# Rotary attention of a twelve-part decoder: projections from rounded halves, with most weights split in the power attention before it

### What is the reference?

```python
h  = layernorm(x)                                     # 128 x 256
q  = (h @ wq).reshape(128, 16, 128)                   # 16 heads
k  = (h @ wk).reshape(128, 4, 128);  v  = (h @ wv).reshape(128, 4, 128)
kc = (c @ wk_ctx).reshape(...);      vc = (c @ wv_ctx).reshape(...)
q, k, kc = rms_norm(q) * qn, rms_norm(k) * kn, rms_norm(kc) * kn
q, k = rope(q), rope(k)                               # x*cos + rotate_half(x)*sin
K, V = concat(kc, k), concat(vc, v)                   # 256 keys, causal on the last 128
x = x + softmax(q @ K.T / sqrt(128) + mask) @ V @ wo  # 4 query heads share a key head
```

### Which lines change?

Each projection is made from rounded halves: high(x) with high(w), high(x) with low(w), low(x) with high(w), two products of 512 columns each, six a piece in place of two float32 products. A class `RotaryInputs` makes the halves. Those of kc, vc, k and q0 are made within the power attention, by one rounding on ScalarE (steps 6 to 13) and one subtraction on GpSimd (steps 7 to 14), in places of the arena that are free by then; so are the context's halves, after its turning. Those of v, q1, q2 and q3 are made within the rotary attention. The pieces go by kind, both sequences in turn, one a step in steps 0 to 15, the context's first; the layer norm moves to step 3 on TensorE and ScalarE, without its warming matmuls. Units alternate between the sequences and begin at step 9. ScalarE, no longer VectorE, copies the turned pieces; VectorE, no longer GpSimd, inverts the sums, and GpSimd scales one step later. The load of the next part's weights waits for six pieces.

```diff
         self.const = self.sb("const_sb", [P, dram["const"].shape[1]])
+        self.rotary_early = self.rounded("rotary_early", *ROTARY_EARLY)
+        self.rotary_keys = self.rounded("rotary_keys", *ROTARY_KEYS)
         self.arena = self.sb("arena", [P, ARENA])
...
+    def rounded(self, name, at, size):
+        with self.nc.sbuf_tensor(f"{name}_offset", [P, at], F32), self.nc.sbuf_tensor(name, [P, size], F32) as tile:
+            return tile
...
+ROTARY_EARLY = (4704, 6144)
+ROTARY_KEYS = (22000, 2048)
...
-def normalise(core, s, tokens=None, before_low=None):
+def normalise(core, s, tokens=None, before_low=None, banks=(0, 1), warm=True):
...
-        keep_clock(core)
+        if warm:
+            keep_clock(core)
...
     block = core.sublayer()
+    ahead = core.rotary = RotaryInputs(core)
...
+            if step >= 7 and step - 7 < 2 * ahead.EARLY:
+                ahead.rest(pool, step - 7)
...
+            if step == HQ:
+                ahead.turn_context(pe)
...
+            if step >= 6 and step - 6 < 2 * ahead.EARLY:
+                if step == 6:
+                    act.wait_ge(core.weights_loaded["L1x"], 16)
+                    act.wait_ge(qk_low_done, 3)
+                ahead.round(act, step - 6)
...
+            if step == HQ + 1:
+                ahead.rest_context(dve)
...
+class RotaryInputs:
+    KINDS = ("kc", "vc", "k", "q0", "v", "q1", "q2", "q3")
+    EARLY = 4
+    SLOT = 2 * KD * 512
+    def __init__(self, core):
+        self.core, self.nc = core, core.nc
+        w = core.weights("L1x")
+        by_row = lambda a: a.rearrange("p (k n) -> p k n", k=KD)
+        self.weights = [by_row(w["q"])[:, :, 512 * int(n[1]):512 * int(n[1]) + 512] if n[0] == "q" else by_row(w[n])
+                        for n in self.KINDS]
+        late = core.carver(core.exact_parts, KD * 2 * N, EXACT_SIZE)
+        slots = [core.rotary_early[:, 0:self.SLOT], core.rotary_early[:, self.SLOT:2 * self.SLOT], core.rotary_keys[:, :],
+                 core.rotary_early[:, 2 * self.SLOT:3 * self.SLOT]] + [late(self.SLOT) for _ in self.KINDS[self.EARLY:]]
+        self.high = [by_row(a[:, 0:KD * 512]) for a in slots]
+        self.low = [by_row(a[:, KD * 512:2 * KD * 512]) for a in slots]
+        context = core.carver(core.exact_parts, EXACT_SIZE - KD * 2 * N, EXACT_SIZE)
+        self.ch, self.cl = context(KD, N), context(KD, N)
+        self.bank = core.bank[0][:, :]
+        names = ("rounded", "split", "context_turned", "context_copied", "context_high", "context_done")
+        self.rounded, self.split, self.turned, self.copied, self.ch_done, self.cl_done = (
+            core.sem(f"rotary_{n}") for n in names)
+    def round(self, act, n):
+        j, k = divmod(n, KD)
+        self.nc.scalar.activation(exact(self.high[j][:, k, :]), self.weights[j][:, k, :], ACT.Copy).then_inc(self.rounded, 1)
+    def rest(self, pool, n):
+        j, k = divmod(n, KD)
+        pool.wait_ge(self.rounded, n + 1)
+        self.nc.gpsimd.tensor_tensor(exact(self.low[j][:, k, :]), self.weights[j][:, k, :], self.high[j][:, k, :],
+                                     ALU.subtract).then_inc(self.split, 1)
+    def turn_context(self, pe):
+        core = self.core
+        for k in range(KD):
+            for b in range(B):
+                last = self.nc.tensor.transpose(self.bank[:, k * N + b * P:k * N + (b + 1) * P],
+                                                core.ctx_sb[:, b, k * P:(k + 1) * P], core.ident)
+        last.then_inc(self.turned, 1)
+    def round_context(self, act):
+        act.wait_ge(self.turned, 1)
+        self.nc.scalar.activation(exact(self.ch.rearrange("p k n -> p (k n)")), self.bank, ACT.Copy).then_inc(self.ch_done, 1)
+        self.nc.scalar.activation(self.core.ctxT.rearrange("p k b t -> p (k b t)"), self.bank, ACT.Copy).then_inc(self.copied, 1)
+    def rest_context(self, dve):
+        dve.wait_ge(self.copied, 1)
+        self.nc.vector.tensor_tensor(exact(self.cl.rearrange("p k n -> p (k n)")), self.bank, self.ch.rearrange("p k n -> p (k n)"),
+                                     ALU.subtract).then_inc(self.cl_done, 1)
...
-    KINDS = ["k", "kc", "q0", "v", "vc", "q1", "q2", "q3"]
-    NP, NU = 2 * len(KINDS), 16
-    ROPES = [n for n in range(NP) if KINDS[n % 8][0] != "v"]
-    VALUES = [n for n in range(NP) if KINDS[n % 8][0] == "v"]
-    NR, NV = len(ROPES), len(VALUES)
-    LEAD, LAG_T, LAG_O, LAG_Y, LAG_X = 8, 2, 3, 4, 3
+    inputs = core.rotary
+    KINDS = inputs.KINDS
+    NP, NU = B * len(KINDS), 16
+    LEAD, LAG_X, LAG_T, LAG_O, LAG_Y = 9, 3, 2, 3, 4
+    PIECE_AT = [*range(16)]
+    NORM_AT = 3
     STEPS = LEAD + NU + LAG_Y
-    ready = {}
-    for r, n in enumerate(ROPES):
-        ready[(n // 8, KINDS[n % 8])] = r + 1
+    ROPES = [n for n in range(NP) if KINDS[n // B][0] != "v"]
+    VALUES = [n for n in range(NP) if KINDS[n // B][0] == "v"]
+    ROPE_STEPS = [PIECE_AT[n] for n in ROPES]
+    ready = {(n % B, KINDS[n // B]): r + 1 for r, n in enumerate(ROPES)}
+    v_ready = {(n % B, KINDS[n // B]): r + 1 for r, n in enumerate(VALUES)}
+    unit = lambda u: (u // 2 % 2, u // 4 * 2 + u % 2)
+    ROUND_AT = {2: 10, 4: 11, 6: 12, 7: 13, 9: 14, 11: 15}
+    REST_AT = {1: (10, 11), 7: (12,), 8: (13,), 10: (14,), 12: (15,)}
...
+    def context_parts(dve):
+        for r in range(B):
+            rope_parts(dve, r)
+    n_vector, n_gpsimd, n_tensor, n_scalar = normalise(core, s, before_low=context_parts, banks=(4, 5), warm=False)
...
+        sp.wait_ge(piece_made, 6)
         core.load(sp, "L1f")
...
-                col = {"k": 0, "kc": 4}.get(kind, 8 + 4 * int(kind[1]) if kind[0] == "q" else 0)
-                factor = sums[:, i, col:col + 4]
+        inputs.rest(pool, 8)
+        inputs.rest(pool, 9)
+        for step in range(LEAD + NU + 1):
+            if step > LEAD:
+                u = step - LEAD - 1
+                pool.wait_ge(total_inv, u + 1)
+                p2 = probs[:, u % 2, :].rearrange("p (h d) -> p h d", h=2)
+                nc.gpsimd.tensor_tensor(p2, p2, total[:, u % 2, :].unsqueeze(2).to_broadcast([P, 2, 256]),
+                                        ALU.mult).then_inc(p_done, 1)
...
-            if step >= LEAD:
-                u = step - LEAD
-                pool.wait_ge(exp_done, u + 1)
-                nc.gpsimd.tensor_tensor(total[:, u % 2, :], total[:, u % 2, :], minus_one, ALU.pow).then_inc(total_inv, 1)
-                pool.wait_ge(total_inv, u + 1)
-                p2 = probs[:, u % 2, :].rearrange("p (h d) -> p h d", h=2)
-                nc.gpsimd.tensor_tensor(p2, p2, total[:, u % 2, :].unsqueeze(2).to_broadcast([P, 2, 256]),
-                                        ALU.mult).then_inc(p_done, 1)
+            for m in REST_AT.get(step, ()):
+                inputs.rest(pool, m)
...
     @block.tensor
     def _(pe):
-        context_features(core, pe, None, ctx_turned, ctxT_done, core.bank[2:4])
-        n_tensor(pe)
-        pe.wait_ge(s["features_done"], B)
-        pe.wait_ge(ctxT_done, B // 2)
-        pe.wait_ge(core.weights_loaded["L1x"], 16)
+        pe.wait_ge(inputs.cl_done, 1)
         for step in range(STEPS):
-            if step < NP:
-                n, i, kind = step, step // 8, KINDS[step % 8]
-                src = ccur if kind[-1] == "c" else xcur
-                rhs = proj["q"][:, :, 512 * int(kind[1]):512 * int(kind[1]) + 512] if kind[0] == "q" else proj[kind]
+            if step == NORM_AT:
+                n_tensor(pe)
+            if step in PIECE_AT:
+                n = PIECE_AT.index(step)
+                j, i, kind = n // B, n % B, KINDS[n // B]
+                tokens, out = slice(i * P, (i + 1) * P), p_bank[n % 2][:, :]
+                high, low = exact(inputs.high[j]), exact(inputs.low[j])
+                xh, xl = (exact(a) for a in ((inputs.ch, inputs.cl) if kind[-1] == "c" else (s["xh"], s["xl"])))
                 if n >= 2:
                     pe.wait_ge(raw_done, sum(m < n - 1 for m in ROPES))
                     if any(m < n - 1 for m in VALUES):
                         pe.wait_ge(v_done, sum(m < n - 1 for m in VALUES))
+                pe.wait_ge(inputs.rounded, KD * (j + 1))
+                if kind[-1] != "c":
+                    pe.wait_ge(s["xh_done"], i + 1)
                 for k in range(KD):
-                    last = nc.tensor.matmul(p_bank[n % 2][:, :], src[:, k, i * P:(i + 1) * P], rhs[:, k, :],
-                                            start=(k == 0), stop=(k == KD - 1))
+                    nc.tensor.matmul(out, xh[:, k, tokens], high[:, k, :], start=(k == 0), stop=False)
+                pe.wait_ge(inputs.split, KD * (j + 1))
+                for k in range(KD):
+                    nc.tensor.matmul(out, xh[:, k, tokens], low[:, k, :], start=False, stop=False)
+                if kind[-1] != "c":
+                    pe.wait_ge(s["features_done"], i + 1)
+                for k in range(KD):
```

(136 more changed lines are left out.)

57 lines of the change are left out of this document (21 added, 36 removed).

### What did one profiled run look like?

How to read it: one execution, slowest core, us unless ns; L and a number is a source line. 1 busy time by engine, 2 the same in 40 slices (tenths; PEclk the granted TensorE clock), 3 DMA queues, 4 the chain that set the end, 5 groups by cost and what they waited for, 6 DMA issues and landing times. The chain is left out here.

```text
span 660.4 us, 10586 instructions; the slowest of 8 cores (639.8 to 660.4 us)
## 1 busy us (share of the span) xinstructions
PE 570.6 (86%) x3708; PEld 470.3 (71%) x3708; DVE 395.6 (60%) x1049; ACT 330.3 (50%) x729; POOL 264.5 (40%) x238
## 2 busy tenths in 40 slices
PE   4999976987897899979899997989678866778997
PEld 4999954554896799944478887954346545658997
DVE  2677767996555466767736214238897353365554
ACT  5877626985663655433455544211235323136663
POOL 2555522010683444126846425204242212017884
PEclk8999978999799899998688886778889977888999
DMA  8960029000913700060000009230000069020000
GB/s 242 332 230 1 2 67 323 11 1 1 323 69 128 262 1 1 2 224 0 2 1 0 1 1 316 106 109 0 1 0 1 1 226 354 20 87 1 2 1 17
DMA packets 4068, 57.33 MB, mean 87 GB/s; under 512 B 560, under 2 KB 816, under 8 KB 1840
## 3 DMA queue, kind: packets, MB, share of 16 engines
q1 hardware_dynamic: 4016, 56.66, 25.6%
HBM read 56.40 MB, written 0.26 MB: 86 GB/s over the span
## 5 line engine op out<-in xcount | busy, mean ns | idle before, releaser
L1043 POOL TENSOR_TENSOR exact_parts<-arena,exact_parts 128x768 fp32r<-128x768 f32 (+1 forms) x43 | 76.3, 1779 | 28.3 <-PE bank L1103 13.3
L219 POOL TENSOR_TENSOR arena<-arena 128x1 f32<-128x1 f32 x24 | 12.8, 551 | 104.7 <-DVE arena L201 104.7
L1062 PE MATMUL bank<-exact_parts 128*128 128x256 f32 x164 | 45.4, 297 | 2.0 <-ACT exact_parts L1135 2.0
L1063 PE MATMUL bank<-exact_parts 128*128 128x256 f32 x164 | 44.6, 292 | 0.0
L1135 ACT ACTIVATE exact_parts<-arena 128x768 fp32r<-128x768 f32 (+1 forms) x43 | 35.2, 819 | 10.2 <-DVE x_tokens L848 5.7
L178 PE MATMUL bank<-const_sb 128*128 128x128 f32 x176 | 29.1, 334 | 12.7 <-PEq L2769 5.3
L178 PEld LDWEIGHTS bank<-const_sb 128*128 128x128 f32 x176 | 26.8, 240 | 16.4 <-DMA const_sb<-in_const 4.2
L1068 PE MATMUL bank<-exact_parts 128*128 128x256 f32 x164 | 34.8, 298 | 1.0 <-POOL exact_parts L1043 0.8
L1062 PEld LDWEIGHTS bank<-exact_parts 128*128 128x128 f32 x164 | 33.2, 202 | 2.4 <-ACT exact_parts L1135 2.4
L1063 PEld LDWEIGHTS bank<-exact_parts 128*128 128x128 f32 x164 | 33.2, 203 | 0.0
L1147 ACT ACTIVATE exact_parts<-bank 128x256 fp32r<-128x256 f32 x43 | 16.5, 384 | 31.5 <-DVE bank L1196 30.0
(11 more groups left out here) (380 smaller groups left out, 1867.9 us busy)
## 6 DMA issues: line engine op xcount, KB each, us to landing
arena<-in_w_L3f SPq DMA_DIRECT2D x1, 9616.0 KB, 33.2
arena<-in_w_L0a SPq DMA_DIRECT2D x7, 1280.0 KB, 22.7
arena<-in_w_L2a SPq DMA_DIRECT2D x1, 6800.0 KB, 23.3
arena<-in_w_L1a SPq DMA_DIRECT2D x1, 6280.0 KB, 23.5
arena<-in_w_L1x SPq DMA_DIRECT2D x1, 6272.0 KB, 22.4
arena<-in_w_L0f SPq DMA_DIRECT2D x1, 6088.0 KB, 23.5
arena<-in_w_L1f SPq DMA_DIRECT2D x1, 3608.0 KB, 13.6
arena<-in_w_L3sel SPq DMA_DIRECT2D x1, 1408.0 KB, 6.8
```

The source lines that it names most:

```text
L1043: nc.gpsimd.tensor_tensor(exact(wl[:, i % LOW_SLOTS, :]), chunk_w[:, c, :], wh[:, i % SLOTS, :], ALU.subtract).then_inc(wl_done, 1)
L1062: nc.tensor.matmul(banks[n], high[:, n * KD + k, :], xh[:, k, :], start=(k == 0), stop=False)
L1063: nc.tensor.matmul(banks[n], high[:, n * KD + k, :], xl[:, k, :], start=False, stop=False)
```

### What were the times without the change?

| | us |
|---|---|
| median of three runs (lowest, highest) | 659.14 (654.51, 687.35) |
| profiled execution: time, span of its slowest core | 662.24, 660.4 |
| spans of the eight cores | 639.8 to 660.4 |
| mean granted clock of cores 2 and 5 | 0.939, 0.890 |

### What did the forecast say?

The prediction took TensorE to set the time where the change acts: 659.1 us less 8 for pieces, less 2 for the inverse, plus 1.5 in the power attention gives 650.6; predicted 650.5 us, range 638 to 664.

### Faster or slower?

The kernel now needs 0.6% more time.

| | us |
|---|---|
| changed kernel, median of 20 (lowest, highest) | 661.52 (656.49, 664.53) |
| kernel before on the same chip, median of 20 | 658.25 |
| ratio, 95% interval | 1.006 (1.0037 to 1.0084) |
| profiled execution: time, span of its slowest core | 664.53, 660.5 |

The kernel became 0.6% slower, about 3.9 us; 9 us less had been forecast. The table cuts the three affected parts out of both traces: a part begins with the first instruction of its layer norm on VectorE. The last two rows, and the sums of the three parts further down, are of cores at a granted clock of 0.93 or more in the rotary attention; the other two of before (4 and 5) were held near 0.81 there.

A forecast was written before the change was run, and what follows sets the result against it.

The forecast's parts named there:

- mostly fit into idle time: Power attention: eight GpSimd splits of 1.42 us and eight ScalarE roundings mostly fit idle time; TensorE 92% busy, 1.5 us more.
- The pieces were mis-sized, 8 us: Rotary attention, pieces running beside units: eight before (18.2 us), seven after (10.3 us), so 8 us less.
- the premise that TensorE alone sets the time: Rotary attention, where pieces and units run together: TensorE busy 21.10 of 21.10 us at clock 0.81, so it sets the time.
- taken as even: Rotary attention's start: moving the norm frees up to 3.6 us, GpSimd's splits of v and q1 count against it; counted even.
- the counterweight: Rotary attention's start: GpSimd splits v and q1, four times 1.42 us, ahead of powers and sums the first scores need.
- the inverse on VectorE: Rotary attention's units: inverting the sums on VectorE shortens a unit's chain; 2 us less, as TensorE hardly waits there.
- the 10 us forecast for this stretch: Rotary attention's units: 8 us less from pieces beside units and 2 us less from the inverse on VectorE.
- strongest way to the other side: Steps 0 to 15 paced by ScalarE and GpSimd, 1.5 us more each; kernel near 675 us; slower by over 2%: 0.10.

### Why was the prediction wrong?

**Main cause.** Rounding four kinds of weights within the power attention, with the context's halves at its end, costs that part 6.9 us (76.8 to 83.7 us), and this is more than the rotary attention gains (99.8 to 102.4 down to about 97.6 us). With the early rounding and splitting alone, ahead of the old rotary attention, the power attention took 83.7 us on five of eight cores; with the roundings but not the splits it took 83.7 us on seven; with the splits but not the roundings 77.2 to 78.6 us; and with the rest of the change but neither, 76.8 to 77.9 us.

**The step that failed: "mostly fit into idle time", 1.5 us.** The prediction let the roundings and splits in the power attention fall into idle time, of which ScalarE had much by its busy share (34 of 64 us), and charged 1.5 us for them; the part grew by 6.9 us. But ScalarE's idle time lay ahead of an instruction that waited for the current head, and the roundings were put behind it, in front of the copy of k that TensorE waits for next. Its eight roundings of 0.62 us sum to 5.0 us. On a core whose clock did not fall there (core 1 when the changed kernel was profiled again on another chip) the eight steps with them took 35.4 us in place of 31.2: 4.2 us, most of their sum. On the other seven they took 37.0 us: behind a wait of 2.0 us for that copy TensorE's clock was at half (1.2 GHz) for 3.4 us, and 37.0 less 35.4 is the other 1.6 us. Core 1 had waits of the same length without that fall, so the wait alone does not decide it, and what does stays open. The turning and rounding of the context at the end of the part is the last 1.1 us: from the last product of scores and decay to the end the part took 7.6 us on every core in place of 6.5 on seven of eight, and still did so when the roundings and splits were gone. 4.2, 1.6 and 1.1 make 6.9. (Core 1 took 80.9 us and not 83.7: the rest of that distance, 1.2 us, lies at the start of the part, where the clock was at half for 3.3 us in place of 6.7.)

**The pieces were mis-sized, 8 us.** The prediction had eight float32 pieces beside units before and seven rounded ones after. It took 2.27 us for a float32 piece, the busy time of its group over sixteen, on a core held at 0.81, and 1.47 us for a rounded one, from a stretch at full clock. The two are not of the same clock, and the group's busy time holds the modelled ends as well. At full clock a float32 piece takes 1.77 us and a rounded one 1.40, so that eight against seven come to 4.4 us and not 8. Nor does the price of a piece show in full: putting the float32 products back in the changed kernel lengthened the rotary attention by only 1.2 to 1.6 us for all sixteen pieces, where the prices give 5.9, and from the first to the last scores, beside the units, by 0.5 us, where seven pieces give 2.6. In the changed kernel TensorE also waits there for GpSimd and ScalarE (below; it is busy 18.62 of 20.00 us in a stretch of pieces and units, against 21.10 of 21.10 before), so the premise that TensorE alone sets the time, read on a core at 0.81, did not carry over. The Trainium skill, "FP8 and Floating Point Precision", "TensorE Precision Notes", counts four passes through the array for true FP32; by that a piece is 4 x 2 x 512 columns, 1.71 us at 2.4 GHz as an estimate, and the trace agrees with its 1.77. The rounded piece's six matmuls start 0.23 us apart, so a piece saves 0.37 us, about a fifth.

**The start of the rotary attention was taken as even; it got later.** The first projection did start earlier, at once in place of 3.5 to 5.0 us into the part. The first scores came 26.2 to 27.7 us into it in the two profiles of the changed kernel, against 23.9 to 26.0 us before on the six cores whose granted clock was not held near 0.81. A part of that is the clock, whose mean up to there was 0.83 to 0.89 in place of 0.91 to 1.00; with the early work taken out, one core at 0.92 had its first scores at 26.2 us, against 25.3 to 25.4 us at 0.93 before. The forecast named GpSimd's splits at the start as the counterweight. TensorE's waits in the rotary attention (changed kernel profiled again, core 4) name GpSimd and ScalarE's copies of turned pieces:

```profile
PE bank L1826 <- POOL arena L1743: 3.9, 2, 2.8
PE bank L1806 <- POOL arena L1766: 2.6, 1, 2.6
PE bank L1817 <- ACT arena L1885: 2.4, 3, 1.4
PE bank L1806 <- ACT arena L1885: 2.4, 1, 2.4
```

Before, the largest were these (core 2):

```profile
PE bank L1718 <- POOL arena L1669: 3.9, 3, 3.2
PE bank L1698 <- DVE arena L1818: 2.9, 3, 1.3
PE bank L1698 <- POOL arena L1661: 1.6, 1, 1.6
```

The wait for GpSimd's scaled probabilities (L1743, before L1669) is the same 3.9 us in both. The one for the k piece that GpSimd scales (L1766, before L1661) grew from 1.6 to 2.6 us, and the waits for copies of turned pieces from 2.9 us, on VectorE, to 4.8 us, on ScalarE. That the splits are what makes GpSimd late was not tried by itself.

**What held.** The rotary attention shrank: from its first scores to those of its last unit it took 58.7 us (changed kernel profiled again, core 4) in place of 63.8 (before, core 1), at a mean granted clock of 0.97 in both. With float32 pieces put back it still took 59.2 us, so most of that comes from the new order and the work moved between engines. The prediction had counted one piece fewer beside the units within its 8 us and the inverse on VectorE as 2 us; which of these it is was not separated. So of the 10 us forecast for this stretch 5.1 came, and only 0.5 of them from the cheaper products: that half of the sum came is luck.

**The sum as measured.** Power attention, rotary attention and the experts behind them together took 213.8 to 215.0 us before on the six cores that were not held, and when the changed kernel was profiled again 218.1 to 218.3 us on seven of eight cores (215.4 on the other), 3 to 4.5 us more. With float32 pieces in the changed kernel the sum was 218.1 to 218.5 us: what the rounded pieces saved in the rotary attention went in the experts, where the clock was at half for 6.8 us in place of 3.4. The whole kernel took 0.6% (3.9 us) more when it was first measured, and 1.0019 times the time before (0.9983 to 1.0055) on another chip; the two intervals overlap, and the second contains 1. In the profile of the first measurement all cores of the changed kernel were held near 0.81 for 15 to 58 us within the first part as well, so not all of the 3.9 us need be owed to the power attention; the 6.9 us within that part do not depend on this. The forecast's strongest way to the other side was that ScalarE and GpSimd set the pace through in-order waits, with 2 us for the power attention. For ScalarE that was the right mechanism; it acted in the power attention rather than in the rotary attention, and cost 5.8 us there (6.9 with the context).

### What carries over to other kernels?

Work moved into an idle engine is free only if the gap lies where the work is put: look at what the engine waits for before the place, and at who waits for its next instruction behind it, not at its busy share (ScalarE was busy 52% of the power attention, and 5.0 us of roundings cost 5.8 us). To price a cheaper form of an instruction, take both prices from stretches at the same granted clock and from the distance between starts, not from a group's busy time. And when a part gets shorter by work done earlier, cut the part that now does the work out of the trace first.

### What did the runs show of the hardware?

**VectorE is stretched by GpSimd's wide instructions.** The same product of 128x256 (sine table) took 502 ns in the mean before (core 2), and 886 ns in the changed kernel (profiled again, core 4), where GpSimd works beside it more often:

```profile
L1850 DVE TENSOR_TENSOR arena<-arena 128x256 f32<-128x256 f32 x10 | 5.0, 502 | 0.0
```

```profile
L1710 DVE TENSOR_TENSOR arena<-arena 128x256 f32<-128x256 f32 x10 | 8.9, 886 | 0.0
```

The two shapes and counts are the same. On all eight cores of that second profile there are 160 products with the sine table. The 80 that lay for less than 0.1 us beside a GpSimd instruction of 512 columns took 0.41 to 0.42 us, every one, also those beside GpSimd's power of a 128x4 tile. Of the 80 others 64 took more than 0.55 us, up to 1.52 us. In the kernel before only 30 of 160 lay so, and 14 of these took more than 0.55 us, up to 1.49 us. That this paces the rotary attention was not tried.

**A third level of the clock, held for pairs of cores.** Beside full and half, a granted clock of 0.81 was held for over 100 us in some executions. In the first profile of the changed kernel it was held for 15 to 58 us within the lightning attention (43 to 77 us in the whole execution), which goes with that part's length there. It came and went with two neighbouring cores at a time: 4 and 5 in the kernel before; all eight with the roundings alone; 0, 1, 6 and 7 with the early work alone; all but 4 and 5 with the splits alone; 2, 3, 6 and 7 without the early work; 6 and 7 with float32 pieces. A held core takes 108.4 to 112.5 us for the old rotary attention in place of 99.8 to 102.4 (core 0, with the early work alone):

```profile
289.69:399.33 109.64, 104.09 (x458) 76.04 (x459) 57.13 (x173) 51.61 (x128) 59.77 (x61) 0.82 0.10 35
```

The Trainium skill, "TensorE: Matmul & The Clock Gate", "Seeing it yourself", tells of a peak-current limiter that takes a whole die to 13/16 (0.8125). The level agrees with the 0.81 here; that a whole die goes together does not, as in the kernel before cores 4 and 5 were held in the rotary attention (0.82 and 0.81 in the mean) while 6 and 7 of the same die were not (0.96 and 0.95). In the old rotary attention 20 of 32 profiled cores were held and with rounded pieces none of 24, but with float32 pieces put back, on a third chip, none of 8 either: whether the change moves this, or the chip does, stays open, and with it whether the kernel without the early work is faster than the one before.
